# A tile's expert weights: from a VectorE copy to a DMA from the resident weights

**Trace summary.** How to read it: one execution, slowest core, us unless ns; L and a number is a source line. 1 busy time by engine, 2 the same in 40 slices (tenths; PEclk the granted TensorE clock), 3 DMA queues, 4 the chain that set the end, 5 groups by cost and what they waited for, 6 DMA issues and landing times.

```text
span 550.1 us, 17151 instructions
## 1 busy us (share of the span) xinstructions
PE 467.3 (85%) x4393; PEld 398.2 (72%) x4393; DVE 428.5 (78%) x1603; ACT 341.3 (62%) x910; POOL 390.5 (71%) x769
## 2 busy tenths in 40 slices
PE   5579999999999999999999999999987875667750
PEld 5457888888888888888888888888766665655540
DVE  6457788988888888888888888989886667466660
ACT  1424687777767777777777777777745642354440
POOL 6321667788887887788888887788756777577774
PEclk9978999999999999999999999999978976698895
DMA  3253465544444444344444444334425233745520
GB/s 87 57 143 105 127 173 152 163 137 125 126 117 136 137 137 130 116 123 123 123 120 136 131 139 128 116 112 124 121 64 146 75 96 121 212 137 154 152 70 16
DMA packets 67462, 67.50 MB, mean 123 GB/s; under 512 B 35139, under 2 KB 58447, under 8 KB 67410
## 3 DMA queue, kind: packets, MB, share of 16 engines
q1 hardware_dynamic: 60498, 53.92, 34.6%
q0 software_dynamic: 6336, 12.47, 7.2%
q10 hardware_dynamic: 576, 0.53, 0.3%
HBM read 40.46 MB, written 26.48 MB: 122 GB/s over the span
## 4 chain that ended last, share of the span: by engine, by line
PE 41%; DVE 30%; issue 12%; ACT 6%; DVEq 4%; DMA 3%; POOL 2%; SPq 1%; POOLq 0%; ACTq 0%
PE ps L1192 13%; DVE nmax L814 6%; PE ps L1366 4%; DVEq L330 3%; DVE rest L847 3%; DVE rec L941 3%; DVE parts L840 3%; ACT parts L632 3%; PE ps L1377 3%; PE ps L1233 3%; PE ps L1237 2%; PE ps L1235 2%; PE ps L1286 2%; PE ps L1249 2%; PE ps L1211 2%
## 5 line engine op out<-in xcount | busy, mean ns | idle before, releaser
L601 ACT ACTIVATE P<-ps 126x378 f32<-126x378 f32 x256 | 123.4, 483 | 61.0 <-PE ps L1251 54.5
L504 POOL TENSOR_SCALAR_AFFINE_SELECT P<-P 126x252 f32<-126x252 f32 x256 | 103.6, 417 | 57.5 <-ACT P L601 55.4
L814 DVE TENSOR_REDUCE nmax<-ps 126x3 f32<-126x378 f32 x256 | 136.8, 545 | 8.7 <-PE ps L1237 8.0
L562 POOL DMA_INDIRECT out_dram<-y,tile_in x70 | 70.4, 1005 | 26.9 <-issue 17.3
L1192 PE MATMUL ps<-tok_w_sb,xT 128*126 128x128 f32 x640 | 84.2, 281 | 2.6 <-DMA tok_b_sb<-in_L_tok_b_dram 2.0
L1192 PEld LDWEIGHTS ps<-tok_w_sb,xT 128*126 128x126 f32 x640 | 78.7, 197 | 3.4 <-DMA tok_b_sb<-in_L_tok_b_dram 2.4
L554 POOL DMA_INDIRECT bins<-rec,slot x64 | 66.8, 1044 | 18.2 <-issue 13.9
L1233 PE MATMUL ps<-K,Q 96*126 96x126 bf16 x256 | 60.9, 238 | 15.0 <-DVE nmax L814 12.9
L1249 PE MATMUL ps<-Q,K 99*126 99x252 bf16 x256 | 72.6, 283 | 0.1
L1237 PE MATMUL ps<-causal,ident_bf 126*126 126x252 bf16 x256 | 71.6, 280 | 0.0
L1235 PE MATMUL ps<-K,Q 96*126 96x252 bf16 x256 | 71.4, 279 | 0.0
(11 more groups left out here) (171 smaller groups left out, 1243.6 us busy)
## 6 DMA issues: line engine op xcount, KB each, us to landing
splits<-parts SPq DMA_DIRECT2D x96, 126.0 KB, 2.3
Q<-splits SPq DMA_DIRECT2D x96, 126.0 KB
K<-splits SPq DMA_DIRECT2D x96, 126.0 KB
tile_in<-bins SPq DMA_DIRECT2D x70, 129.0 KB, 2.4
xt<-in_x_dram SPq DMA_DIRECT2D x32, 128.0 KB, 2.7
out_dram<-y,tile_in POOLq DMA_INDIRECT x70, 2.5
experts<-in_L_ffn_W_dram SPq DMA_DIRECT2D x2, 512.0 KB
bins<-rec,slot POOLq DMA_INDIRECT x64
```

The source lines that it names most:

```text
L504: g.affine_select(out=diag, in_=diag, compare_op=ALU.is_ge, fill=0.0, base=0, pattern=[[0, 2], [1, HALF]], channel_multiplier=-1).then_inc ...
L562: g.indirect_dma_start(out.rearrange("b t u -> (b t) u"), bass.IndirectOffsetOnAxis(ap=tile_in[:, t % RING, IDCOL:REC].bitcast(I32), axis= ...
L601: a.activation(P[0:HALF, hd, :], ps[0:HALF, TRN + hd % 2, 0:TRI], ACT.Exp).then_inc(exp_sb, 1)
L814: v.tensor_reduce(nmax[0:HALF, b.r % 2, :, 0, hd], ps[0:HALF, NAT + hd % 2, 0:TRI].rearrange("p (c s) -> p c s", c=3), AX.X, ALU.max, nega ...
```

**Starting point.**

| | before |
|---|---|
| time, median of 3 runs | 554.79 us (552.24 to 559.25) |
| time of the profiled execution | 551.87 us, span 550.1 us |
| PE busy | 467.3 us (85%) |
| DVE busy | 428.5 us (78%) |
| ACT busy | 341.3 us (62%) |
| POOL busy | 390.5 us (71%) |

**Reference program.**

```python
h = tok(x)                                # (32, 252, 128)
h = h + attn(layernorm(h))
xt = layernorm(h).reshape(-1, 128)
probs = softmax(xt @ Wr + br)
G, idx = max(probs, -1), argmax(probs, -1)
h1 = relu(einsum('nh,ehf->nef', xt, W1) + b1)       # 8 experts, 128 x 128
eo = einsum('nef,efh->neh', h1, W2) + b2
h  = h + (G[:, None] * eo[n, idx[n]]).reshape(h.shape)
```

**Modification.** The 128 x 385 slice of a tile's expert is brought by a DMA within SBUF, `experts` to `expert`, that SyncE issues right behind the tile's record load and onto the same semaphore, into a ring of 16 buffers instead of 4. SyncE reads the experts' numbers into registers; VectorE's register loads and copies are gone, and with them the semaphore `expert_sb`. SyncE's first loads wait for the expert plan and for the bias column of `experts`, which VectorE writes earlier in that step. Two planning tables shrink from 70 to 44 tiles (they hold one plan at a time).

```diff
-        expert = sb("expert", [128, 4, W_COLS])
+        expert = sb("expert", [128, RING, W_COLS])
-        passed = sb("passed", [1, TILES, E])
-        skipped = sb("skipped", [1, TILES, E])
+        passed = sb("passed", [1, SURE, E])
+        skipped = sb("skipped", [1, SURE, E])
...
-        def slot_done(eng, ring, t):
+        def slot_done(eng, ring, t, dmas=1):
             if t >= 0:
-                eng.wait_ge(ring[t % len(ring)], 16 * (t // len(ring) + 1))
+                eng.wait_ge(ring[t % len(ring)], 16 * dmas * (t // len(ring) + 1))
...
                 if isinstance(i.k, int) and i.n == PLAN_STEP:
-                    sp.wait_ge(s_rows, 1)
+                    sp.wait_ge(s_experts, 1)
+                    sp.wait_ge(loads, 16 * 11)
+                    sp.wait_ge(b1T_sb, 1)
...
                     if t % GROUP == 0:
                         rows = load_values(sp, row_i, t, min(GROUP, TILES - t), PAD_TILE)
+                        owners = load_values(sp, expert_i, t, min(GROUP, TILES - t), E - 1)
                     slot_done(sp, y_out, t - RING)
                     sp.dma_start(tile_in[:, t % RING, :], bins[...]).then_inc(t_in[t % RING], 16)
+                    sp.dma_start(expert[:, t % RING, :],
+                                 experts[:, bass.ds(owners[t % GROUP], 1), :].rearrange("p a c -> p (a c)")).then_inc(t_in[t % RING], 16)
...
-            def copy_expert(t):
-
-                if t % GROUP == 0:
-                    dve.wait_ge(s_experts, 1 if t < SURE else 2)
-                    for m, e in enumerate(load_values(dve, expert_i, t, min(GROUP, TILES - t), E - 1)):
-                        tile_experts[m] = e
-                tile_done(dve, y_half, t - 4)
-                v.tensor_copy(expert[:, t % 4, :],
-                              experts[:, bass.ds(tile_experts[t % GROUP], 1), :].rearrange("p a c -> p (a c)")).then_inc(expert_sb, 1)
...
             def tile_turn(t):
-                if t < TILES:
-                    copy_expert(t)
...
             def tile_T(t):
-                slot_done(pe, t_in, t)
+                slot_done(pe, t_in, t, dmas=2)
...
             def tile_hid(t):
-                tile_done(pe, expert_sb, t)
                 tile_done(pe, tT_sb, t)
...
-                mm(ps[:, bank_hid(t), 0:128], expert[:, t % 4, 0:D], tT[:, t % 2, :],
+                mm(ps[:, bank_hid(t), 0:128], expert[:, t % RING, 0:D], tT[:, t % 2, :],
```

More of the change, by code:

```diff
@@ L64, in build @@
     assert TOKENS % 128 == 0 and T % 2 == 0 and TOKENS + 128 <= BIN and D == 128 and E == 8
-    assert STEP_TILES <= SURE <= TILES
+    assert STEP_TILES <= SURE <= TILES <= 2 * SURE
     bins = nc.dram_tensor("bins", [E * BIN + 128, REC], F32, kind="Internal").ap()
@@ L241, in build @@
         s_tail = sem("s_tail")
-        b1T_ps, b1T_sb, expert_sb, y_half = sem("b1T_ps"), sem("b1T_sb"), sem("expert_sb"), sem("y_half")
+        b1T_ps, b1T_sb, y_half = sem("b1T_ps"), sem("b1T_sb"), sem("y_half")
         passed_waits = sem("passed_waits")
@@ L444, in _ @@
             load_tiles(STEP_TILES + GROUP, SURE)
-            sp.wait_ge(s_rows, 2)
+            sp.wait_ge(s_experts, 2)
             for n in range(4):
@@ L691, in tile_relu @@
                 a.activation(hidT[:, t % 2, :], ps[:, bank_hid(t), 0:128], ACT.Relu,
-                             bias=expert[:, t % 4, 3 * D:W_COLS]).then_inc(hid_sb, 1)
+                             bias=expert[:, t % RING, 3 * D:W_COLS]).then_inc(hid_sb, 1)
             def tile_turn(t):
@@ L1024, in first_bias @@
                 dve.wait_ge(b1T_sb, 1)
-            tile_experts = {}
-            def copy_expert(t):
-                if t % GROUP == 0:
-                    dve.wait_ge(s_experts, 1 if t < SURE else 2)
-                    for m, e in enumerate(load_values(dve, expert_i, t, min(GROUP, TILES - t), E - 1)):
-                        tile_experts[m] = e
-                tile_done(dve, y_half, t - 4)
-                v.tensor_copy(expert[:, t % 4, :],
-                              experts[:, bass.ds(tile_experts[t % GROUP], 1), :].rearrange("p a c -> p (a c)")).then_inc(expert_sb, 1)
             def add_bias2(t):
@@ L1040, in add_bias2 @@
                 tile_done(dve, y_sb, t - 2)
-                v.tensor_tensor(y_part[:, t % 2, :], ps[:, bank_y(t), 0:D], expert[:, t % 4, 2 * D:3 * D], ALU.add).then_inc(y_half, 1)
+                v.tensor_tensor(y_part[:, t % 2, :], ps[:, bank_y(t), 0:D], expert[:, t % RING, 2 * D:3 * D], ALU.add).then_inc(y_half, 1)
             def gate(t):
@@ L1065, in tile_step @@
                     if hd == 1:
+                        first_bias()
                         dve.wait_ge(slots_moved, KNOWN)
@@ L1074, in tile_step @@
                     if hd == 5:
-                        first_bias()
                         keep_done(SURE)
@@ L1081, in tile_step @@
                             finish(t - 1)
-                        copy_expert(t)
-                        copy_expert(t + 1)
                     if hd == 5:
@@ L1089, in tile_step @@
                         finish(NARROW - 1)
-                    if hd % 2 == 0:
-                        copy_expert(t)
-                    elif t - 2 >= NARROW:
+                    if hd % 2 and t - 2 >= NARROW:
                         finish(t - 2)
@@ L1376, in tile_y @@
                 tile_done(pe, y_half, t - 2 if t > STEP_TILES else t - 1)
-                mm(ps[:, bank_y(t), 0:D], hidT[:, t % 2, :], expert[:, t % 4, D:2 * D], start=True, stop=True).then_inc(y_ps, 1)
+                mm(ps[:, bank_y(t), 0:D], hidT[:, t % 2, :], expert[:, t % RING, D:2 * D], start=True, stop=True).then_inc(y_ps, 1)
             def tile_turn(t):
```

**Outcome.** New time over old: 1.058, so slower.

| | before | after |
|---|---|---|
| median | 553.77 us | 591.41 us |
| ratio, 95% interval | | 1.058 (1.045 to 1.071) |
| profiled execution | 551.87 us | 585.94 us |
| its span | 550.1 us | 584.2 us |
| last scatter into the bins starts | 460.48 us | 464.93 us |

The kernel is 5.8% slower. Two of the four executions after the change, at 595 us, ran at a lower granted clock; the ratio leaves such executions out, the medians do not. In the profiled executions 34.1 us were added, most of them between two landmarks: from the last scatter into the bins (attention is over) to the last scatter to the output it took 82.2 us before (542.64 - 460.48) and takes 111.8 us now. That is 29.6 us; 4.4 us lie ahead of it.

A forecast was written before the change was run, and what follows sets the result against it. The prediction took VectorE's chain of waits as the apparent bound of the expert tiles, with GpSimd's output scatter close beside it and limiting the gain: 554.8 - 3.5 - 2 + 1.5 = 550.8 us, range 542 to 566.

The forecast's parts named there:

- SyncE gets a second set of register loads: On SyncE in the expert tiles: this second set, later landings and the DMA engines' load together cost 1.5 us.
- The bytes: DMA engines in the expert tiles: 395 KB a tile, 197 KB of it new, about 1.38 us against the scatter's 1.3.
- The end can come earlier only by what GpSimd idles beyond its own gap: Expert tiles: GpSimd waits 7.8 us for VectorE's result, less 13 gaps of 0.33 us, so 3.5 us gained.
- Two microseconds gained in the 16 tiles interleaved with attention: There VectorE sheds about 10.6 us, mostly in the shadow of TensorE and GpSimd; 2 us counted as gain.
- SyncE's issues fall behind: Rival for the expert tiles: about 1.6 us each, 54 x 0.3 us more, 571 us; slower by over 2% had 0.22.

**Why the prediction was wrong.**

The forecast was 550.8 us, within 542 to 566; the measured median is 591.4 us, and the kernel is 5.8% slower than before.

**The main cause is SyncE's instruction time.** The change moves VectorE's register loads to SyncE and doubles its DMA issues. Per four tiles SyncE then runs 8 issues (a pair takes 1.26 us) and two sets of register loads (1.34 us each), 7.98 us on average or 2.0 us a tile, where GpSimd's output scatter needs 1.28. The 54 tiles that run alone stretch from 82.2 to 111.8 us, 29.6 of the 34.1 us that the profiled execution gained. With one set of register loads taken away, all bytes and issues kept, SyncE took 6.3 us per four tiles and the kernel 565.5 us; with the weights of four tiles in one DMA as well, 556.6 us, no longer to be told from before (ratio 1.011, 0.995 to 1.026).

**"SyncE gets a second set of register loads", charged with 1.5 us together with later landings.** This is the step that failed. No sum of SyncE's instructions was made, only of bytes. The trace of before had the prices. Attention's transfers leave SyncE every 0.64 us when nothing holds them (385.27, 385.92, 386.55 us), and VectorE's register loads kept it idle 1.15 us per four tiles (12.7 us in 11 groups). Eight times 0.64 plus twice 1.15 gives an estimate of 7.4 us per four tiles, already above GpSimd's 5.1. SyncE's share of the old chain, 1%, said only that it had slack at half the work.

**The bytes: about 1.38 us a tile by an estimate of 280 to 290 GB/s.** The rate was about a tenth too low: with four tiles in one DMA the engines moved 295 GB/s at 0.93 busy, some 317 full. But the bytes were the wrong resource. With the transfer cut to an eighth and all issues kept SyncE still took 8.0 us per four tiles and the kernel 588.1 us, as slow as the changed one. The bytes matter only after SyncE is relieved: 4.6 us of the tiles' stretch between the two profiled executions, with overlapping ratios. The Trainium skill, "DMA: Bandwidth & Descriptors", section "Issuing engines are not separate DMA queues", says that starting transfers from several engines saves only the sequencer's time to initiate them, "usually small relative to the DMA itself". In this kernel it was not small: a 197 KB transfer takes 0.49 us to issue and would move in about 0.7 us at 290 GB/s (an estimate from this case's rows), and the issues, with the register loads between them, set the pace.

**"The end can come earlier only by what GpSimd idles beyond its own gap", 3.5 us.** The view of GpSimd as the bound of the tiles was right, but it holds only when nothing slower feeds it. With SyncE relieved and the bytes cut the stretch fell from 82.2 to 77.3 us, 4.9 us, near the 3.5 foreseen.

**Two microseconds gained in the 16 tiles interleaved with attention.** The stretch from a fixed attention transfer to the last bin scatter went from 53.4 to 58.3 us instead. TensorE waited 3.74 us in order for the first tile's weights, whose transfer now waits for the expert plan and for SyncE's register loads. In a kernel with one DMA of an eighth of the bytes per four tiles, from fixed experts, sending the first weights ahead of the plan took that stretch from 56.7 to 51.2 us, 2.2 below the kernel before. With weights that follow the plan they cannot be sent so early, so no run shows that the 2 us can be had. SyncE's backlog adds to it: it sent the attention's last transfer (Q<-nmaxT) 7.6 us after the copy that it carries was ready, and TensorE waited 0.93 us for it.

**The rival, "SyncE's issues fall behind", at about 1.6 us a tile and 571 us.** It was named and was the right one, but its size was not worked out from rows: 2.0 us a tile.

TensorE's granted clock fell as well: 0.67 from 500 to 520 us (0.83 before), and 0.50, the lower of its two levels (1.2 of 2.4 GHz), from 520 us to the end. TensorE had less to do by then: 49 matmuls recorded from 500 to 520 us against 83 before. With an eighth of the bytes the clock stayed low (0.63 and 50 matmuls); with four tiles in one DMA it was 0.91 (80 matmuls). It did not set the pace: with one set of register loads taken away it was 0.67 too, and yet the tiles' stretch was 22.7 us shorter (89.1 against 111.8).

**What to carry to other kernels.**

When work moves to the engine that issues DMAs, add up that engine's instructions per unit of work, issues and register loads alike, and set the sum against the pace of the bound: a low share in the chain only says how much slack there was. Here five issues per four tiles with a constant source cost it least; that kernel leaves out which expert a tile uses, and none was measured that both relieves SyncE and picks the right expert. Look also at what else the issuer sends: a transfer of another stage queues behind the new ones. And a transfer that feeds the first piece of a new stage should be sent before the plan of that stage, if it can be, since TensorE, which works in order, holds the matmuls behind it (3.74 us here).

**What the runs showed of the hardware.**

- A DMA instruction on SyncE took 0.33 us after a pause, 0.44 us right behind another one, and 0.49 us for the copy within SBUF (197 KB). The cut to 16 of 128 partitions did not make it cheaper (0.53 us); four tiles' weights in one (788 KB) took 0.61 us.
- A set of four register loads took 1.34 us: 0.29 us for the table load and then about 0.25 us per value, the check of its bounds included. The Trainium skill, "DMA: Bandwidth & Descriptors", section "Latency and other measured facts", puts a floor of about 600 ns on a tensor load and says that the compiler unrolls four times by default to amortize it; here the load instruction itself showed a median of 0.30 us (experts) and 0.39 us (rows), and the arithmetic per value was the larger part, so the measurement decides.
- The copy within SBUF of rows of 1540 bytes ran at the rate of the loads from HBM or better: 295 GB/s in all at 0.93 busy with four tiles' weights in one DMA, against 146 GB/s at 0.50 before (both from 500 to 520 us).
- The transfers of four tiles' weights (788 KB) landed in a median of 4.9 us, and beside them the output scatters landed in 4.3 instead of 2.6 us.
